# First stage of a Perceiver block: halves and sums of the weights on VectorE, first pair's context split in the last step

## The diff under test

The steps of the first stage are written out instead of looped. VectorE makes the low halves of Wq, Wk, Wv and Wo and the sums of blocks, each at the end of a step; GpSimd keeps only the identity matrix and the low halves of the first pair's context. ScalarE makes the high halves of Wv and Wk inside steps 6 and 2. Wk is loaded and prepared before Wv. In step 0 the transposes for step 1 stand behind the third and fourth product. VectorE makes the sums of the first pair's context at the end of its step 6, and ScalarE their high halves between the evictions of step 7. The choice among the feed-forward weights (select) and the products of the context's last row (last_values) are moved. The arithmetic is the same.

```diff
-            sp.dma_start(w["res"], io["Wv"]).then_inc(weights_in[1], 16)
+            load(1)
             sp.dma_start(w["xl"], io["Wk"]).then_inc(weights_in[2], 16)
             sp.dma_start(last_t[:], io["ctx_last"]).then_inc(last_in, 16)
-            load(2, 0)
-            load(3, 1)
-            store(0, 0)
-            load(4, 0)
-            store(1, 1)
-            with sp.Fori(1, NSUP // 2 - 2) as i:
-                load(i * 2 + 3, 1)
-                store(i * 2, 0)
-                load(i * 2 + 4, 0)
-                store(i * 2 + 1, 1)
-            sp.wait_ge(parts_lo, 2 * NP)
-            sp.dma_start(w["xl"], io["Wo"]).then_inc(weights_in[3], 16)
-            load(NSUP - 1, 1)
-            store(NSUP - 4, 0)
-            sp.wait_ge(lo_done, 2)
-            load_context(sp, io, w, 0)
-            store(NSUP - 3, 1)
-            store(NSUP - 2, 0)
-            store(NSUP - 1, 1)
+            sp.dma_start(w["res"], io["Wv"]).then_inc(weights_in[1], 16)
+            for s in range(NSUP):
+                if s + 2 < NSUP:
+                    load(s + 2)
+                if s == 4:
+                    sp.wait_ge(parts_lo, NP)
+                    sp.dma_start(w["xl"], io["Wo"]).then_inc(weights_in[3], 16)
+                if s == 6:
+                    sp.wait_ge(lo_done, 2)
+                    load_context(sp, io, w, 0)
+                if s >= 1:
+                    store(s - 1)
+            store(NSUP - 1)
...
-        CHUNKS_AFTER = ((0, 1), (2, 3), (), ())
...
+        def chunks_after(s, g):
+
+            if s == NSUP - 1:
+                return ()
+            return (((), (), (0, 1), (2, 3)) if s == 0 else ((0, 1), (2, 3), (), ()))[g]
...
             def weight_parts(k):
                 act.wait_ge(weights_in[1 + k], 16)
+                act.wait_ge(sums_done, len(SUMS) * (2 - k))
                 for i in range(NP):
-                    if i in SUMS:
-                        act.wait_ge(sums_done, len(SUMS) * (k + 1))
                     act.copy(w[kinds[k] + "_hi"][i], whole(k, i)).then_inc(parts_hi, 1)
 
-
-            def step(s, par, norm=True, turn=True):
-                if isinstance(s, int) and s < 2:
-                    weight_parts(s)
-                elif isinstance(s, int) and s == NSUP - 2:
-                    weight(3, w["wo_hi"], w["xl"])
+            def step(s):
                 for g in range(C):
                     act.wait_ge(q_mm, s * 4 + (g + 1))
                     if g == 0:
-                        wait(act, q_stored[par], stored_before(s))
-                    act.activation(q[par][:, :, g, :], ps[:, PROJ[g % 2], :].rearrange("p (a t) -> p a t", t=64),
+                        wait(act, q_stored[s % 2], s // 2 * 16)
+                    act.activation(q[s % 2][:, :, g, :], ps[:, PROJ[g % 2], :].rearrange("p (a t) -> p a t", t=64),
                                    ACT.Identity, bias=bqs[:, g:g + 1], scale=SCALE).then_inc(q_evac, 1)
-                    if turn:
-                        for c in CHUNKS_AFTER[g]:
-                            high(s + 1, 1 - par, c)
+                    for c in chunks_after(s, g):
+                        high(s + 1, c)
+                    if s == NSUP - 1:
+                        for n in ((0, 1), (2, 3), (4, 5), (6,))[g]:
+                            combined_high(act, w, 0, 0, n)
+                    if g == 1 and s in (2, 6):
+                        weight_parts(1 if s == 2 else 0)
+                if s == 4:
+                    act.wait_ge(weights_in[3], 16)
+                    act.copy(w["wo_hi"][:], w["xl"]).then_inc(hi_done, 1)
...
-            for n in range(NP):
-                combined_high(act, w, 0, 0, n)
...
+            def weight_low(hi_count, lo, src, hi):
+                dve.wait_ge(hi_done, hi_count)
+                dve.tensor_tensor(lo[:].rearrange("p c n -> p (c n)"), src.rearrange("p c n -> p (c n)"),
+                                  hi[:].bitcast(F32).rearrange("p c n -> p (c n)"), ALU.subtract).then_inc(lo_done, 1)
+
+            def weight_sums(k):
+
+                first = 4 * (1 - k)
+                dve.wait_ge(weights_in[1 + k], 16)
+                wait(dve, parts_lo, (1 - k) * NP)
+                dve.tensor_tensor(whole(k, 4), block_of(k, 0, 1), block_of(k, 1, 1), ALU.add).then_inc(sums_done, 1)
+                dve.tensor_tensor(whole(k, 6), block_of(k, 0, 0), block_of(k, 0, 1), ALU.subtract).then_inc(sums_done, 1)
+                dve.wait_ge(sums_done, first + 1)
+                dve.tensor_tensor(whole(k, 5), whole(k, 4), block_of(k, 0, 0), ALU.subtract).then_inc(sums_done, 1)
+                dve.wait_ge(sums_done, first + 3)
+                dve.tensor_tensor(whole(k, 2), block_of(k, 1, 0), whole(k, 5), ALU.subtract).then_inc(sums_done, 1)
+
+            def weight_lows(k, parts):
+                for i in parts:
+                    dve.wait_ge(parts_hi, (1 - k) * NP + (i + 1))
+                    dve.tensor_tensor(w[kinds[k] + "_lo"][i], whole(k, i), w[kinds[k] + "_hi"][i].bitcast(F32),
+                                      ALU.subtract).then_inc(parts_lo, 1)
...
             largest_logit()
-            ln_start(0, 0, 1)
-            ln_end(0, 0)
-            select()
+            ln_start(0)
+            ln_end(0)
+            weight_low(1, wq_lo, raw[:], wq_hi)
+            lows(0)
             dve.wait_ge(consts_in, 48)
             dve.tensor_scalar(bqs[:], bq[:], SCALE, None, ALU.mult).then_inc(bqs_done, 1)
-            ln_start(1, 1, 1)
-            lows(0, 0)
-            ln_end(1, 1)
-            step(0, 0)
-            step(1, 1)
-            with dve.Fori(1, NSUP // 2 - 1) as i:
-                nth[0] = i + 2
-                step(i * 2, 0)
-                step(i * 2 + 1, 1)
-            step(NSUP - 2, 0, norm=False)
-            last_values()
-
-            dve.wait_ge(q_mm, (NSUP - 1) * 4)
-            dve.wait_ge(w["ctx_in"], 32)
-            dve.wait_ge(parts_lo, 2 * NP)
-            for n in range(NP):
-                combine(dve, w, 0, 0, n)
+            ln_start(1)
+            ln_end(1)
+            select()
+            for s in range(NSUP):
+                if s + 2 < NSUP:
+                    ln_start(s + 2)
+                if s + 1 < NSUP:
+                    lows(s + 1, (0, 1))
+                if s + 2 < NSUP:
+                    ln_end(s + 2)
+                if s + 1 < NSUP:
+                    lows(s + 1, (2, 3))
+                if s == 1:
+                    weight_sums(1)
+                elif s == 2:
+                    weight_lows(1, range(4))
+                elif s == 3:
+                    weight_lows(1, range(4, NP))
+                    last_values()
+                elif s == 4:
+                    weight_sums(0)
+                elif s == 5:
+                    weight_low(2, w["wo_lo"], w["xl"], w["wo_hi"])
+                elif s == 6:
+                    weight_lows(0, range(NP))
+
+                    dve.wait_ge(parts_lo, 2 * NP)
+                    dve.wait_ge(w["ctx_in"], 32)
+                    for n in range(NP):
+                        combine(dve, w, 0, 0, n)
...
+            for s in range(NSUP):
+                step(s)
+                if s == 2:
+                    last_values()
...
-            pool.wait_ge(hi_done, 1)
-            pool.tensor_tensor(wq_lo[:], raw[:], wq_hi[:].bitcast(F32), ALU.subtract).then_inc(lo_done, 1)
-            for k in range(2):
-                pool.wait_ge(weights_in[1 + k], 16)
-                wait(pool, parts_lo, k * NP)
-                pool.tensor_tensor(whole(k, 4), block_of(k, 0, 1), block_of(k, 1, 1), ALU.add).then_inc(sums_done, 1)
-                pool.wait_ge(sums_done, 4 * k + 1)
-                pool.tensor_tensor(whole(k, 5), whole(k, 4), block_of(k, 0, 0), ALU.subtract).then_inc(sums_done, 1)
-                pool.tensor_tensor(whole(k, 6), block_of(k, 0, 0), block_of(k, 0, 1), ALU.subtract).then_inc(sums_done, 1)
-                pool.wait_ge(sums_done, 4 * k + 2)
-                pool.tensor_tensor(whole(k, 2), block_of(k, 1, 0), whole(k, 5), ALU.subtract).then_inc(sums_done, 1)
-                for i in range(NP):
-                    pool.wait_ge(parts_hi, k * NP + (i + 1))
-                    pool.tensor_tensor(w[kinds[k] + "_lo"][i], whole(k, i), w[kinds[k] + "_hi"][i].bitcast(F32),
-                                       ALU.subtract).then_inc(parts_lo, 1)
-            pool.wait_ge(hi_done, 2)
-            pool.tensor_tensor(w["wo_lo"][:], w["xl"], w["wo_hi"][:].bitcast(F32), ALU.subtract).then_inc(lo_done, 1)
             for n in range(NP):
                 combined_low(pool, w, 0, 0, n)
 
```

More of the change, by code:

```diff
@@ L252, in _, with load, store @@
         def _(sp):
-            def load(s, par):
+            def load(s):
                 wait(sp, transposed, 4 * (s - 1))
-                sp.dma_start(x[:, par], io["x"][s].rearrange("t p n -> p t n")).then_inc(x_in[par], 16)
-            def store(s, par):
```

(110 more changed lines are left out.)

## What the kernel has to compute

```python
x = x + _L0_xattn_ref(_layernorm(x), ctx_1024, ctx_1024, mask, Wq, bq, Wk, bk, Wv, bv, Wo, bo)
x = x + _L0_attn_ref(_layernorm(x), Wqkv, Wout)
x = x + _L0_ffn_ref(_layernorm(x), W, b, logits, u)     # W[argmax(log_softmax(logits) + gumbel(u))]
...
# in _L0_xattn_ref: x (128, 32, 512), context (128, 257, 512), 16 heads
q = _split_heads(query @ Wq + bq)
k = _split_heads(key @ Wk + bk)
v = _split_heads(value @ Wv + bv)
```

## Baseline

| | |
|---|---|
| time, median of 3 | 2521.83 us |
| the profiled execution: time, span | 2520.83 us, 2518.9 us |
| busy: PE, DVE, ACT, POOL | 95%, 63%, 53%, 30% |
| first matmul of the second stage | 159.56 us |
| granted TensorE clock, 30 to 40, 40 to 50, 160 to 170 us | 0.50, 0.80, 0.82 |
| spacing of 128x512 matmuls in the first stage at full clock | 0.233 us |
| eight transposes at full clock | 0.80 us to the next product |
| DVE, one TENSOR_TENSOR 128x512 in the first stage without POOL beside it | 0.69 us (of SBUF), 0.62 us (of PSUM) |
| DVE, normalising one step without POOL beside it | about 5.0 us for the deviation, 1.90 us for the rest |

### Its profile

The page is one execution under the profiler, slowest core; times in us unless marked ns, Lnnn a source line. Parts: engine busy times, 40 slices in busy tenths (PEclk is TensorE's granted clock), DMA queues, the critical chain, the costliest instruction groups (busy, mean ns, idle before and its releaser), DMA issues. The chain is left out here.

```text
span 2518.9 us, 78087 instructions
## 1 busy us (share of the span) xinstructions
PE 2402.2 (95%) x30240; PEld 2157.3 (86%) x30240; DVE 1576.0 (63%) x4482; ACT 1332.3 (53%) x3106; POOL 767.6 (30%) x579
## 2 busy tenths in 40 slices
PE   4989999999999999999999999999978999999998
PEld 3779999999999999999999999999967777777776
DVE  8636666666666666666666666666655456645545
ACT  3336565565565655655656556555545434434342
POOL 5032333423324334233243332332412122211222
PEclk8999999999999999999999999999979999999999
DMA  4431212212112112121121221211221101111001
GB/s 138 150 118 60 80 54 62 74 54 74 61 61 71 58 61 75 56 75 58 61 75 54 68 68 54 80 56 61 71 98 55 42 10 51 50 50 50 0 34 51
DMA packets 80063, 162.42 MB, mean 64 GB/s; under 512 B 9476, under 2 KB 25860, under 8 KB 80004
## 3 DMA queue, kind: packets, MB, share of 16 engines
q1 hardware_dynamic: 80004, 161.59, 19.3%
HBM read 136.39 MB, written 25.17 MB: 64 GB/s over the span
## 5 line engine op out<-in xcount | busy, mean ns | idle before, releaser
L173 POOL TENSOR_TENSOR split_lo<-raw,split_hi 128x512 fp32r<-128x512 f32 x256 | 324.8, 1291 | 1115.2 <-DVE raw L157 1093.3
L962 PE MATMUL b_ps<-split_hi,wk_hi 128*128 128x256 f32 x1024 | 292.7, 286 | 10.3 <-PEq L198 10.3
L962 PE MATMUL b_ps<-wv_hi,split_hi 128*128 128x256 f32 x1024 | 294.4, 287 | 0.0
L962 PE MATMUL b_ps<-wv_lo,split_hi 128*128 128x256 f32 x1024 | 287.7, 281 | 0.0
L962 PE MATMUL b_ps<-wv_hi,split_lo 128*128 128x256 f32 x1024 | 287.5, 281 | 0.0
L962 PE MATMUL b_ps<-split_hi,wk_lo 128*128 128x256 f32 x1024 | 287.1, 280 | 0.0
L962 PE MATMUL b_ps<-split_lo,wk_hi 128*128 128x256 f32 x1024 | 286.7, 280 | 0.0
L677 ACT ACTIVATE b_sm<-b_sm,b_low 128x257 f32<-128x257 f32 x512 | 254.1, 499 | 40.5 <-DVE b_low L751 40.5
L686 ACT ACTIVATE b_sm<-b_sm,b_rinv 128x256 f32<-128x256 f32 x512 | 218.9, 499 | 90.1 <-DVE b_rinv L766 90.1
L173 POOL TENSOR_TENSOR split_lo_rest<-sums,split_hi_rest 128x512 fp32r<-128x512 f32 x192 | 263.0, 1401 | 0.0
L652 ACT COPY b_m<-b_ps 128x512 f32<-128x512 f32 x128 | 75.0, 586 | 314.3 <-PE b_ps L962 314.3
(11 more groups left out here) (205 smaller groups left out, 6445.7 us busy)
## 6 DMA issues: line engine op xcount, KB each, us to landing
raw<-ctx_dram SPq DMA_DIRECT2D x128, 514.0 KB, 4.1
b_mask_raw<-mask_dram SPq DMA_DIRECT2D x256, 64.2 KB, 1.9
raw<-x_scratch SPq DMA_DIRECT2D x16, 1024.0 KB, 6.0
a_x<-x_dram SPq DMA_DIRECT2D x8, 1024.0 KB, 5.2
b_qt<-q_scratch SPq DMA_DIRECT2D x64, 128.0 KB, 2.0
b_x<-x_dram SPq DMA_DIRECT2D x32, 256.0 KB, 4.4
x_scratch<-b_x SPq DMA_DIRECT2D x32, 256.0 KB, 2.0
out_dram<-raw SPq DMA_DIRECT2D x7, 1024.0 KB, 4.5
```

Of the source, the lines that this page charges most:

```text
L173: pool.tensor_tensor(w["x_lo"][par][i], w["x_sum"][i], w["x_hi"][par][i].bitcast(F32), ALU.subtract).then_inc(w["x_lo_done"], 1)
L962: last = pe.matmul(bank(i)[:, a, :], one[:, d, rows], two[:, d, :], start=(n < 4 and (a, d, k) == (0, 0, 0)), stop=((a, d, k) == (1, 1, 2) ...
```

## Timing with the edit

Run time went up by 5.5%.

The changed kernel takes 2659.43 us (median of 4, 2657.97 to 2659.98) against 2521.57 us before in the same comparison: a ratio of 1.0547 with a 95% interval of 1.0529 to 1.0565. It is 138 us slower, and those microseconds do not come from the stage that was changed.

The account below looks back on a forecast made before the run. TensorE was taken to set the time, except in the first stage, where it is idle at both ends. The terms summed as 2521.8 - 19.6 + 1 - 7 - 1.5 = 2494.7, say 2495 us, range 2487 to 2504.

Parts of the forecast that it names:

- the rest of the kernel is unchanged: Everything outside the first stage: claimed to stay as it was, with no term in the sum.
- the rival that was named: First stage: VectorE doesn't fit, six steps each wait 3.5 us for low halves, about 2524 us; chance of slower 0.02.
- the first product would start at 18.7 instead of 38.27 us: Start of first stage: with GpSimd silent VectorE finishes normalisation and low halves sooner, a gain of 19.6 us.
- The steps of 512 tokens: First-stage steps: VectorE's 9.5 us plus 2.8 to 4.8 just fits TensorE's 12.9 us; 1 us more of stalls.
- The end of the first stage: TensorE's 10.3 us idle there shrinks: GpSimd ends 2.5 us after the last product, plus 0.5 us; 7 us gained.
- 1.5 us of spared low clock behind that idle time: Just after the first stage's end: shorter TensorE idle time should spare about 1.5 us of low clock.
- The sum of these terms: Whole kernel: 2521.8 - 19.6 + 1 - 7 - 1.5 = 2494.7, say 2495 us.

## Looking back

### Why the prediction was wrong

The forecast was 2495 us, with a range of 2487 to 2504; the time was 2659.43 us.

The main cause of the measured outcome is the place of the second stage's loop in TensorE's program, a loop of 1597 instructions that the change did not touch. Instructions are fetched in pieces of 16.4 KB, 256 instructions each. With 60 idle instructions put ahead of the changed kernel's first stage, and nothing else, it took 2493.35 us, 27.6 us less than the kernel before; without them it takes 2659.43 us. In the changed kernel the loop fetches its instructions anew, nine pieces an iteration (304 fetches in all instead of 43). TensorE waits 3.8 us in the mean at the loop's first matmul, each of the 29 times that it goes back there, with nothing in the profile that holds it, and then runs part of the iteration at the lower clock (in one iteration 128x256 matmuls come 0.21 us apart for 2.5 us, and then 0.12), which costs another 1.9 us: an iteration takes 58.7 us in the mean instead of 53.0. Over the loop that is 165 us, 109.5 of idle time and 55.7 of slower work. That the place within a piece decides was shown from four sides: 20 instructions more put it right (2494.38 us), 256 more, one whole piece, did not (2668.89 us), 60 more on VectorE and ScalarE did not (2664.22 us), and 215 more in the kernel before, with its first stage untouched, cost that one 104 us (2624.68 us).

From where the waits stand and how many instructions were added, it can be estimated that the loop touched eight pieces in every kernel that waited and seven in every one that did not. Several of these kernels were run once only, but each with the loop's pieces lost took over 100 us more than the same kernel with them kept.

The Trainium skill, "Runtime: NRT & Kernel Launch", section "Instruction fetch mechanics", says that TensorE's instruction memory holds 2048 instructions (128 KiB) and is refilled in blocks of 16 KiB or 256 instructions. The trace agrees on the size of a block (16.4 KB a fetch). As an estimate from that page of the Trainium skill: eight blocks fit; with one block fetched ahead a loop that touches seven needs eight, and one that touches eight needs nine, which do not fit. The nine fetches of an iteration are in line with it, but no run here shows the block ahead by itself. The same section of the Trainium skill says that a taken branch waits for a fetch when its target is outside a window of two blocks. A wait at the branch target is what the trace shows (4.03 us in one iteration), but the window is wider here: a loop that touches seven blocks ran without any fetch between 300 and 1800 us, and the measurement decides. The same section of the Trainium skill calls the cost of crossing a block boundary mostly hidden. For this loop the measurement decides, and the fetches cost 165 us.

Point by point:

- The step that failed is in the first sentence of the prediction, "the rest of the kernel is unchanged". The work of the rest was unchanged, its place was not, and that put 165 us at nothing. The trace of the kernel before and the diff held the warning: queue 8, which brings the instructions, had 42 transfers in the whole run and none between 300 and 1800 us, so the loop ran from what TensorE had kept, and the diff replaced TensorE's loop of the first stage by code that is 237 instructions longer. This was in no term of the sum and not in the rival that was named.
- That VectorE is slow in the first 38 us because GpSimd works beside it, and that the first product would start at 18.7 instead of 38.27 us: right, with GpSimd silent four normalisations take 1.92 us instead of 7.98, and the product starts at 18.45. (The terms add up to 18.6; the low half of Wq took 2.29 us, not 2.8.)
- The steps of 512 tokens: VectorE was said to just fit its work beside TensorE's, with 1 us more of stalls. It fits, with 0.3 us more. From the first product to the end of the last it is 111.3 us (18.45 to 129.75), before 111.0 us (38.27 to 159.56 - 10.31).
- The end of the first stage: 7 us were to be gained from TensorE's idle time of 10.3 us, as GpSimd would end 2.5 us after the last product and the block 0.5 us later. GpSimd ends 2.58 us after it, and the idle time is 2.92 us: right, 7.4 us gained.
- 1.5 us of spared low clock behind that idle time: missed in the changed kernel, where the first 15 us of the second stage run at 0.80 granted, against 0.87 before. In the kernel with 60 instructions more the same idle time of 2.92 us was followed by a clock of 1.00, and it came from the second stage's first matmul to VectorE's conversion of the mask for the fifth pair in 112.2 us, against 113.6 before and 114.4 in the changed kernel. So the 1.5 us came in one kernel and not in the other, and what decides it stays open.
- The sum of these terms is 27.1 us to be gained. Measured were 26.1 us at the fifth pair of the changed kernel, and 27.6 us in the time of the kernel with the loop put right. The rival that was named, VectorE not fitting its steps, did not occur; no wait of TensorE for low halves in the first stage of the changed kernel is longer than 1.9 us. The forecast of 2495 us fits the kernel with 60 idle instructions more to 2 us, but that is not the kernel that was forecast.

### What to carry to other kernels

A change that lengthens or shortens an engine's program moves every loop behind it. For a large TensorE loop (here 6.2 pieces of 256 instructions), look at the instruction queue in the profile: no fetches during the loop, or some in each iteration, and compare that number before and after each change. Judge the change only once the loop has as few as before. Where a kernel gets slower in code that was not touched, with idle time put down to "issue" at or shortly behind the first instruction of a loop, try a few idle instructions ahead of it before the change is given up; here the change itself is worth 1.1% and the place of the loop costs 6.7%. A wait that the profile puts down to another engine is worth a check too: with 215 idle instructions in the kernel before, 25.3 us at the loop's head stood under GpSimd's name, though the low half that was needed had ended 6.5 us earlier at the return that was looked at.

### What the runs showed of the hardware

- The edge is sharp: 20 of 256 instruction slots decide between 2494.38 and 2659.43 us.
- A loop that does not fit costs no fixed amount, with the same 304 or 305 fetches. At the changed kernel's own place within a piece three kernels lost 160, 165 and 169 us over the loop; 20 instructions ahead of it 157 us were lost, and 22 ahead of it, in the kernel before, 105 us. Why was not tried further.
- A wait on a semaphore that has long its value is not free at the head of TensorE's program: from 236 to 256 instructions of two waits each the transposes started 2.16 us later (27.39 to 29.55 us), about 0.11 us for each instruction.
- VectorE made the low half of Wq (128x2048) in 2.29 us; the prediction had scaled it from 128x512 to 2.8 us.
